# Recommendation tower on eight cores: first gathers of one and a half steps, turned one by one, and all first copies of T on ScalarE

## What was changed

Sets 0 to 3 become four small sets of one, two, one and two steps. Each of four gathers of 117 rows brings one and a half steps. Set m is turned as soon as gather m is there, by two matmuls against columns of the identity, one for each half of the partitions; an even one brings its step whole and one half of the next step, which stays in the turn bank until the odd one has brought the rest. ScalarE now reads the diagonal's values from `cyclic` in place of the turn bank. The later sets keep three steps and two gathers; their waits are now 1, 4 and 7 sets of products and 9 blocks of T. ScalarE spreads sets 0 to 3 and makes all copies of the first T (four instructions), and VectorE spreads set 4 alone, where it spread sets 1 and 2 and copied three chunks before. The load and the sum of W0 are cut behind chunk 3; the second part of the sum comes after the products of step 3, and ScalarE rounds the sum after its copies instead of ahead of them. TensorE turns set 4 after the fourth chunk of the first G and set 5 after its last.

The core of the diff (the semaphores' declarations are left out; `w0_loaded` becomes a list of two):

```diff
...
...
 FIRST_ORDER = (5, 0, 1, 2, 3, 4)
-TURNS = {(1, 0): 3, (1, 3): 4, (2, 0): 5, (3, 0): 6, (3, 3): 7, (4, 3): 8, (5, 0): 9, (6, 0): 10}
+TURNS = {(1, 3): 6, (2, 0): 7, (3, 0): 8, (3, 3): 9, (4, 3): 10, (5, 0): 11, (6, 0): 12}
 STARTERS = 3
...
 MULTIPLY_AFTER = {2: (0, 3), 3: (0, 3), 4: (0, 3), 5: (0, 3), 6: (0, 3), 7: ()}
-GATHER_AFTER_PRODUCTS = {3: 4, 4: 6}
-GATHER_AFTER_G = {5: 1}
-GATHER_AFTER_T = {6: 17, 7: 21, 8: 28, 9: 31, 10: 38}
+GATHER_AFTER_PRODUCTS = {2: 1, 3: 4, 4: 7}
+GATHER_AFTER_T = {5: 9, 6: 17, 7: 21, 8: 28, 9: 31, 10: 38}
 LOAD_AFTER = (22, 24, 25, 34, 36, 41, 43, 44, 46, 48)
-FIRST_COPIES = ((5,), (0, 1))
-DVE_COPIES = (2, 3, 4)
-DVE_SPREADS = (1, 2)
+FIRST_COPIES = ((5,), (0, 1), (2, 3), (4,))
+DVE_SPREADS = (4,)
+PACKED = 4
 W1_PARTS = ((0, 7), (7, 14), (14, 21), (21, 28), (28, 34), (34, FEATURES))
 WARM_UPS = 4
+W0_SPLIT = 3
+def first_of(m):
+    return (0, 1, 3, 4)[m] if m < PACKED else TRIO * (m - 2)
 def steps_of(m):
-    return min(TRIO, STEPS - TRIO * m)
+    return (1, 2, 1, 2)[m] if m < PACKED else min(TRIO, STEPS - first_of(m))
+def set_of(step):
+    return max(m for m in range(SETS) if first_of(m) <= step)
+def packed(q, m):
+    count = (2, 1)[q] if m % 2 == 0 else (1, 2)[q]
+    return slice(0, FEATURES * count) if q == 0 else slice(FEATURES * (TRIO - count), FEATURES * TRIO)
 def ap_of(base, offset, axes):
...
...
         def turned_rows(m):
-            return turn_bank[:, 0:steps_of(m) * FEATURES].rearrange("p (t f) -> p t f", f=FEATURES)
+            skipped = first_of(m) % TRIO if m < PACKED else 0
+            columns_of = slice(skipped * FEATURES, (skipped + steps_of(m)) * FEATURES)
+            return turn_bank[:, columns_of].rearrange("p (t f) -> p t f", f=FEATURES)
+        def cyclic_count(m):
+            return m + 1 - sum(d < m for d in DVE_SPREADS)
         def cyclic_parts(m):
-            out = cyclic[:, :].rearrange("p (s f) -> p s f", f=CYCLE)[:, TRIO * m:TRIO * m + steps_of(m)]
+            out = cyclic[:, :].rearrange("p (s f) -> p s f", f=CYCLE)[:, first_of(m):first_of(m) + steps_of(m)]
             return turned_rows(m), out[:, :, 0:FEATURES], out[:, :, FEATURES:CYCLE]
...
...
             sp.dma_start(ids_sb[:, :, :], ids).then_inc(ids_loaded, 16)
-            sp.dma_start(w0_parts[0][:, :, :], pairs_a).then_inc(w0_loaded, 16)
+            sp.dma_start(w0_parts[0][:, 0:W0_SPLIT, :], pairs_a[:, 0:W0_SPLIT, :]).then_inc(w0_loaded[0], 16)
+            sp.dma_start(w0_parts[0][:, W0_SPLIT:, :], pairs_a[:, W0_SPLIT:, :]).then_inc(w0_loaded[1], 16)
             for (lo, hi), after in zip(W1_PARTS, LOAD_AFTER):
...
...
             pool.wait_ge(rows_known, 1)
-            for m in range(TRIOS):
+            for m in range(PACKED):
+                pool.indirect_dma_start(
+                    rows[:, m // 2, DIM * (m % 2):DIM * (m % 2 + 1)], None, table,
+                    bass.IndirectOffsetOnAxis(ap=row_sb[:, m:m + 1], axis=0),
+                ).then_inc(gathered[m], 16)
+            for m in range(2, TRIOS):
                 if m in GATHER_AFTER_PRODUCTS:
                     pool.wait_ge(products_ready, GATHER_AFTER_PRODUCTS[m])
-                if m in GATHER_AFTER_G:
-                    pool.wait_ge(g_done, GATHER_AFTER_G[m])
                 if m in GATHER_AFTER_T:
                     pool.wait_ge(t_done, GATHER_AFTER_T[m])
-                n = steps_of(m) * FEATURES
+                n = steps_of(m + 2) * FEATURES
                 for q in range(2):
...
                         bass.IndirectOffsetOnAxis(ap=row_sb[0:n, 2 * m + q:2 * m + q + 1], axis=0),
-                    ).then_inc(gathered[m], 16)
+                    ).then_inc(gathered[m + 2], 16)
         @block.tensor
...
             def turn(m):
-                pe.wait_ge(gathered[m], 32)
-                if m >= 1 and m - 1 not in DVE_SPREADS:
-                    pe.wait_ge(diagonal_ready, m)
+                pe.wait_ge(gathered[m], 16 if m < PACKED else 32)
                 if m - 1 in DVE_SPREADS:
                     pe.wait_ge(early_cyclic, DVE_SPREADS.index(m - 1) + 1)
-                n = steps_of(m) * FEATURES
-                nc.tensor.transpose(turn_bank[:, 0:n], rows[0:n, m, :], ident[0:n, 0:n]).then_inc(turned, 1)
+                elif m >= 1:
+                    pe.wait_ge(cyclic_ready, cyclic_count(m - 1))
+                if m >= PACKED:
+                    n = steps_of(m) * FEATURES
+                    nc.tensor.transpose(turn_bank[:, 0:n], rows[0:n, m - 2, :], ident[0:n, 0:n]).then_inc(turned, 1)
+                    return
+                for q in range(2):
+                    cols = packed(q, m)
+                    count = cols.stop - cols.start
+                    to = 0 if m % 2 == 0 else FEATURES * (TRIO - count // FEATURES)
+                    last = nc.tensor.matmul(turn_bank[DIM * q:DIM * (q + 1), to:to + count],
+                                            rows[:, m // 2, DIM * (m % 2):DIM * (m % 2 + 1)],
+                                            ident[0:TRIO * FEATURES, cols], start=True, stop=True)
+                last.then_inc(turned, 1)
             def take_t(u, chunks, steps):
...
...
                             pe.wait_ge(products_ready, step + 1)
-                            pe.wait_ge(diagonal_ready, step // TRIO + 1)
+                            pe.wait_ge(diagonal_ready, set_of(step) + 1)
                         col = STEP_COLS * t
...
...
             turn(0)
-            warm_up(1)
             warm_up(1, 2)
+            turn(1)
+            warm_up(1, 2)
+            turn(2)
             take_t(0, range(WHOLE), (0,))
-            turn(1)
+            turn(3)
             take_t(0, range(WHOLE), (1, 2))
...
             take_t(0, (WHOLE,), range(QUAD))
-            turn(2)
             for c in range(CHUNKS):
                 take_first_g(0, c)
-            turn(TURNS[1, 0])
+                if c == 3:
+                    turn(4)
+            turn(5)
             take_t(1, range(*GROUPS[0]), range(QUAD))
...
             def spread_diagonal(m):
-                x = cyclic_parts(m)[1] if m in DVE_SPREADS else turned_rows(m)
-                steps = slice(TRIO * m, TRIO * m + steps_of(m))
+                x = cyclic_parts(m)[1]
+                steps = slice(first_of(m), first_of(m) + steps_of(m))
                 if m in DVE_SPREADS:
                     act.wait_ge(early_cyclic, DVE_SPREADS.index(m) + 1)
+                else:
+                    act.wait_ge(cyclic_ready, cyclic_count(m))
                 if m == 0:
...
...
             spread(0)
-            act.wait_ge(w0_summed, 1)
-            act.activation(w0_high[:, :, :], w0_sum[:, :, :], ACT.Copy).then_inc(w0_high_ready, 1)
-            spread_diagonal(1)
+            spread(1)
+            spread(2)
+            spread(3)
             for chunks in FIRST_COPIES:
...
...
                     act.activation(t_first[0][:, chunks[0], :], g_bank[:, 0:COLS], ACT.Copy).then_inc(high_kept, 1)
-            spread_diagonal(2)
-            spread(TURNS[1, 0])
+            spread_diagonal(4)
+            act.wait_ge(w0_summed, 1)
+            act.activation(w0_high[:, :, :], w0_sum[:, :, :], ACT.Copy).then_inc(w0_high_ready, 1)
+            spread(5)
             keep_g(0)
...
             nc.vector.tensor_scalar(tail_sign[:, :], minus_low[:, :], 2.0, 1.0, ALU.mult, ALU.add).then_inc(signs_set, 1)
-            dve.wait_ge(w0_loaded, 32)
-            nc.vector.tensor_tensor(w0_sum[:, :, :], w0_parts[0][:, :, :], w0_parts[1][:, :, :], ALU.add).then_inc(w0_added, 1)
-            dve.wait_ge(w0_added, 1)
-            dve.wait_ge(signs_set, 2 + QUAD)
-            nc.vector.tensor_scalar(w0_sum[:, WHOLE, :], w0_sum[:, WHOLE, :], tail_sign[:, :], 0.0,
-                                    ALU.mult, ALU.add).then_inc(w0_summed, 1)
-            def cyclic_count(m):
-                return m + 1 - len(DVE_SPREADS)
+            def sum_weights(first, end, part):
+                dve.wait_ge(w0_loaded[part], 32)
+                nc.vector.tensor_tensor(w0_sum[:, first:end, :], w0_parts[0][:, first:end, :], w0_parts[1][:, first:end, :],
+                                        ALU.add).then_inc(w0_added, 1)
+            sum_weights(0, W0_SPLIT, 0)
             def multiply(step):
-                if step // TRIO > DVE_SPREADS[-1]:
-                    dve.wait_ge(cyclic_ready, cyclic_count(step // TRIO))
-                elif step // TRIO in DVE_SPREADS:
-                    dve.wait_ge(early_cyclic, DVE_SPREADS.index(step // TRIO) + 1)
+                m = set_of(step)
+                if m in DVE_SPREADS:
+                    dve.wait_ge(early_cyclic, DVE_SPREADS.index(m) + 1)
+                else:
+                    dve.wait_ge(cyclic_ready, cyclic_count(m))
                 if step >= RING and step % QUAD == 0:
...
             def multiply_pair(step):
-                dve.wait_ge(cyclic_ready, cyclic_count((step + 1) // TRIO))
+                dve.wait_ge(cyclic_ready, cyclic_count(set_of(step + 1)))
```

(47 more changed lines are left out.)

## The program it belongs to

```python
e = stack([tbl_f[ids[:, f]] for f in range(39)], axis=1)      # (512, 39, 64)
h1 = einsum('bid,bjd,ijh->bhd', e, e,  W0)                    # 39*39 pairs -> 128
h2 = einsum('bid,bjd,ijh->bhd', e, h1, W1)                    # 39*128 pairs -> 128
z  = concatenate([h1, h2], axis=1).sum(axis=-1)               # (512, 256)
h  = concatenate([z, dense_ctx], axis=1)
y  = relu(relu(h @ W_top1 + b_top1) @ W_top2 + b_top2) @ W_top3
```

## Where the time went without the edit

| | before |
|---|---|
| time, median of three runs (us) | 87.76 (86.65 to 87.77) |
| time of the profiled execution (us) | 87.49 |
| its span, slowest core (core 5) (us) | 85.9 |
| spans of cores 0 to 3 (us) | 81.6, 82.3, 82.2, 82.0 |
| spans of cores 4 to 7 (us) | 83.5, 85.9, 83.8, 85.5 |
| TensorE busy, core 5 | 77.1 us, 90% of the span |
| VectorE / ScalarE / GpSimd busy | 57.0 / 37.6 / 26.8 us |
| granted TensorE clock | 1.000 on cores 0 to 6, 0.995 on core 7 |

### Profiler output for the unedited kernel

The page is one execution under the profiler, slowest core; times in us unless marked ns, Lnnn a source line. Parts: engine busy times, 40 slices in busy tenths (PEclk is TensorE's granted clock), DMA queues, the critical chain, the costliest instruction groups (busy, mean ns, idle before and its releaser), DMA issues.

```text
span 85.9 us, 3194 instructions; the slowest of 8 cores (81.6 to 85.9 us)
## 1 busy us (share of the span) xinstructions
PE 77.1 (90%) x1243; PEld 63.6 (74%) x1243; DVE 57.0 (66%) x91; ACT 37.6 (44%) x107; POOL 26.8 (31%) x30
## 2 busy tenths in 40 slices
PE   1995966996998999999999799999999999999961
PEld 1441546772897686889998599889999999989950
DVE  3735858936999969499977877898988606200030
ACT  4200802402787733566642488258465338030140
POOL 3187750674580383700746301820000000000000
PEclk9999999999999999999999999999999999999999
DMA  0960110011000000069620175116545000000000
GB/s 3 271 172 22 26 28 0 8 28 28 4 22 14 4 21 15 14 164 265 217 51 1 28 210 154 44 20 210 183 128 149 0 0 0 4 8 0 8 0 4
DMA packets 3042, 5.42 MB, mean 63 GB/s; under 512 B 934, under 2 KB 1472, under 8 KB 3028
## 3 DMA queue, kind: packets, MB, share of 16 engines
q1 hardware_dynamic: 2180, 4.13, 16.5%
q0 software_dynamic: 704, 0.64, 3.7%
q10 hardware_dynamic: 144, 0.46, 1.8%
HBM read 5.22 MB, written 0.00 MB: 61 GB/s over the span
## 4 chain that ended last, share of the span: by engine, by line
PE 68%; DVE 10%; issue 8%; DMA 5%; another core or an unknown queue 3%; POOL 2%; ACT 1%; DVEq 0%; ACTq 0%; POOLq 0%
PE banks L366 31%; PE banks L389 22%; DVE products L654 7%; PE banks L472 6%; PE banks L414 5%; DMA rows<-table,row_sb 3%; DMA ids_sb<-ids 2%; PE banks L334 2%; PE banks L456 2%; POOL rows L305 1%; PE banks L486 1%; DVE products L702 1%; DVE cyclic L697 1%; DVE products L704 1%
## 5 line engine op out<-in xcount | busy, mean ns | idle before, releaser
L366 PE MATMUL banks<-diagonal,products 128*64 128x80 f32 (+1 forms) x832 | 33.7, 236 | 2.6 <-issue 1.3
L366 PEld LDWEIGHTS banks<-diagonal,products 128*64 128x64 f32 (+1 forms) x832 | 29.6, 134 | 7.7 <-issue 6.8
L305 POOL DMA_INDIRECT rows<-table,row_sb x22 | 25.8, 1173 | 27.2 <-PE banks L366 16.8
L670 DVE TENSOR_TENSOR t_low<-banks,t_high 128x320 fp32r<-128x320 f32 x36 | 16.6, 487 | 9.2 <-ACT t_high L537 7.2
L537 ACT ACTIVATE t_high<-banks 128x320 fp32r<-128x320 f32 x36 | 15.3, 437 | 14.0 <-PE banks L366 12.4
L664 DVE TENSOR_TENSOR products<-cyclic 128x1638 f32<-128x1638 f32 x10 | 18.6, 1856 | 0.0
L389 PE MATMUL banks<-t_high,w_high 128*128 128x320 f32 (+1 forms) x42 | 13.8, 329 | 0.1
L389 PE MATMUL banks<-t_high,w_low 128*128 128x320 f32 (+1 forms) x42 | 12.9, 307 | 0.0
L389 PE MATMUL banks<-t_low,w_high 128*128 128x320 f32 x36 | 11.1, 307 | 0.0
L654 DVE TENSOR_TENSOR products<-cyclic 128x819 f32<-128x819 f32 x11 | 10.4, 1011 | 0.2
L414 PE MATMUL banks<-t_first,w_sum 128*128 128x320 f32 (+1 forms) x28 | 8.5, 442 | 0.7 <-issue 0.7
(11 more groups left out here) (55 smaller groups left out, 44.7 us busy)
## 6 DMA issues: line engine op xcount, KB each, us to landing
w_sb<-w SPq DMA_DIRECT2D x4, 448.0 KB
top_sb<-top SPq DMA_DIRECT2D x4, 256.0 KB, 2.8
w_part<-pairs_b ACTq DMA_DIRECT2D x1, 448.0 KB
w_part<-pairs_a SPq DMA_DIRECT2D x1, 448.0 KB
w_sb<-w SPq DMA_DIRECT2D x1, 384.0 KB
rows<-table,row_sb POOLq DMA_INDIRECT x22
w_sb<-w SPq DMA_DIRECT2D x1, 320.0 KB
top_dense<-top SPq DMA_DIRECT2D x1, 32.0 KB, 2.7
```

What stands on the lines that cost most here:

```text
L305: pool.indirect_dma_start(rows[0:n, m, DIM * q:DIM * (q + 1)], None, table, bass.IndirectOffsetOnAxis(ap=row_sb[0:n, 2 * m + q:2 * m + q + ...
L366: last = nc.tensor.matmul(t_bank[row:row + count, col:col + STEP_COLS], products[:, step % RING, pair:pair + count], diagonal[:, step, :], ...
L670: nc.vector.tensor_tensor(t_low[u % 2][:, c, :], t_bank_of(u, c)[:, 0:COLS], t_high[u % 2][:, c, :], ALU.subtract).then_inc(low_kept, 1)
```

## Timing with the edit

The edit cost 5.8% of the run time.

| | before | after |
|---|---|---|
| time, median of four runs (us) | 87.59 | 92.42 |
| ratio, 95% interval | | 1.0575 [1.0505, 1.0645] |
| spans of cores 0 to 3 (us) | 81.6, 82.3, 82.2, 82.0 | 84.6, 84.0, 83.7, 85.0 |
| spans of cores 4 to 7 (us) | 83.5, 85.9, 83.8, 85.5 | 85.5, 90.1, 85.7, 90.7 |

A forecast was written before the change was run, and what follows sets the result against it. It took a relay between TensorE, ScalarE and VectorE to bound the first 24 us, with TensorE nearly solid later. Gain and loss cancelled on the slowest core; 0.5 us off for a stall gave 87.76 - 0.5 = 87.3 us, range 85.4 to 89.1.

The forecast's parts named there:

- this term: Later gathers, held until seven sets of products: they come about 0.8 us late for their turns.
- way to the other side: Whole kernel: products start 1.0 us late with nothing won ahead, gathers about 0.8 us late for their turns; 89.6 us.
- gain and loss cancel on the slowest core: Up to the six products: 1.0 us lost on their path, 0 to 1.0 us won ahead; the two cancel.
- unexplained stalls: Slowest core: VectorE waits 1.21 and 1.79 us for unnamed releasers; stalls of over 1 us may fall anywhere, widening the range.
- One gather for the first products instead of two: Start of the first products: up to 1.0 us of TensorE's wait goes on core 5, nothing on core 3.
- The turn behind four chunks of G: Set 4's turn, 2.3 us after G begins: six products start at 18.6 us against 17.58 on core 3, 1.0 us lost.
- VectorE's stall of 1.79 us ahead of the tail's copy: Slowest core: the stall would partly fall into VectorE's wait for the turn anyway; 0.5 us taken off.

## Looking back

### Why the prediction was wrong

The forecast was about no change, 87.3 us; measured were 92.42 us. **The main cause is the gathers behind the first four: the change issues them at worse times.** With only the first four gathers left in, the changed kernel took 84.38 us and the kernel before 84.29. So the later gathers cost the kernel before some 3.3 us and the changed one some 8; the 4.8 us between the whole kernels is carried by them, and the small sets, the extra turns and ScalarE's copies add nothing that these runs could tell (to some 0.7 us). The gathers cost in two ways.

1. *They come late, on every core.* The wait for seven sets of products (the products of seven steps) let GpSimd idle for 2.73 us on core 3 (of the faster die, cores 0 to 3), and TensorE then stood 1.23 and 0.61 us at the turns of sets 6 and 7. With the old waits put back into the change these two waits were gone on the faster die, and its spans fell from a median of 84.3 to 82.5 us (before: 82.1). The prediction had this term, at 0.8 us, but only in its way to the other side and not in its sum; on core 3 it measured 1.84 us. That is the step that failed first: the time at which each later gather is issued was never followed through to the turn that needs it. The old waits left time for GpSimd's 1.0 to 1.6 us for each gather; the new ones put four in a row just ahead of their use.

2. *They are under way while TensorE issues T densely, which slows the slower die (cores 4 to 7).* This is the second step that failed, and the larger one on the core that sets the time: the forecast let gain and loss cancel on the slowest core and took its unexplained stalls for noise that "may fall anywhere". They come with the gathers. On cores 5 and 7 the 80 matmuls of the first T came five at a time and took 6.8 and 7.7 us for the 3.16 us of core 3; on core 7 a stretch at half clock followed (0.59 granted between 16 and 20 us), on core 5 none. On all four cores of that die the first hole of each T began 0.36 to 0.53 us after the start of a gather. With set 5's gathers held back until the first T was through, 74 matmuls ran in 2.79 us on a core of the slower die (cores 0 to 3 in that session), and the first hole of the second T moved from the 61st matmul to the 41st, with the gathers. With only the first four gathers left, no such hole was seen on any core, VectorE's unexplained stalls were gone from the kernel before so cut, and the two dies were level. With TensorE's code moved back by 48 instructions the first hole of the second T stayed behind the 60th or 61st matmul. Why a gather holds these cores up is not shown.

How much belongs to each way can be read on core 7, the slowest, in the two profiled executions. It was 2.3 us behind the kernel before at the start of the second T (23.79 for 21.45 us) and 3.9 us at the start of the T behind it (29.76 for 25.85): up to there it stood for no late rows, and the holes and the half clock are what its timeline shows in the main. The last 1.3 us came at the turn of set 7, where TensorE waited 1.65 us for rows. On the faster die the late rows are nearly the whole loss. No experiment separates the two on the slowest core. The new waits alone, put into the kernel before, made it 3.5% slower (interval 2.6 to 4.5%), about 3.1 us. The old waits in the changed kernel did not bring it back either (90.03 to 93.54 us): there the gathers of set 5 went out at 13.51 us on the slowest core, under the first T, with holes until its end at 20.9 us. So the parts don't add up.

What else the forecast weighed:

- One gather for the first products instead of two was to win up to 1.0 us on core 5 and nothing on core 3. Core 5 began its first products at 9.14 us for 9.05, as its ids came later in that execution and its first gather was issued at 5.56 us for 4.17; core 3 began 0.45 us earlier (8.82 for 9.27 us), and so did the median of the eight cores (8.85 for 9.29). But T began at 10.11 us for 10.09 on core 3, with two more turns ahead of it, so this gain did not reach TensorE there.
- The turn behind four chunks of G was to start the six products 1.0 us late, at 18.6 us. On core 3 they started at 17.70 us, 0.1 us after before's. The sum took G's start from the kernel before (15.51 us); it began at 14.59 us, because the last 80 matmuls of the first T began 0.40 us earlier and took 3.16 us in place of 3.68, of which 0.38 us had been a wait for products. The second T started 0.64 us early on core 3. This gain was real, and was lost at the next two turns. On core 5 the six products started at 22.69 us for 21.02, behind the holes of the first T.
- Half a microsecond was taken off for VectorE's stall of 1.79 us ahead of the tail's copy on core 5; no row gave that size. After the change VectorE of core 5 waited 0.97 us for T at that copy and 2.21 us for the turn of set 4 behind it, so nothing was won there.

### What to carry to other kernels

When a change moves a producer that is held back by progress marks, follow every mark to its new time: a wait for "seven sets" is another moment once the sets come sooner or later, and it can be too late for the turn that needs the rows or right under the busiest stretch. Read stalls that the profile can't name beside what GpSimd and the DMA queues do at that time, on all cores, before calling them noise: here a gather began some half a microsecond ahead of each first hole. To see what a stream of transfers costs, leave it out of both kernels: here that named the main cause in one pair of runs.

### What the runs showed of the hardware

While indirect gathers were issued and landing, TensorE on the cores of one die, most of all on two of its four, issued about five matmuls of 80 columns in 0.8 us, where a core of the other die with the same program issued 80 in 3.2 us. VectorE stood as well: in the kernel before, VectorE of core 5 waited 1.21 and 1.79 us without a named releaser, and with only the first four gathers left such waits were gone. The gathers move little meanwhile (27 GB/s between 12 and 16 us on core 7 of the changed kernel, where the slice from 4.5 to 6.8 us of its page shows 231). It was cores 5 and 7 in the first session and cores 1 and 3 in the later ones. Not every gather does it: in the kernel before, with gathers issued at 22.30 and 23.98 us, core 7 ran the last 68 matmuls of the second T in 2.57 us without such holes. What in the chip holds these cores up, and why on one die only, stays open: the trace names no releaser.
